# Queries of the first attention projected feature by row, rotated in two blocks of partitions

### What is the reference?

```python
q_lat = rmsnorm(hidden_states @ q_a_w, q_a_norm_w)          # rank 192
q = (q_lat @ q_b_w).reshape(b, s, H, QKD).transpose(0, 2, 1, 3)
q_nope, q_pe = (q[..., :NOPE], q[..., NOPE:])                # 128 and 64
kv_lat, k_pe = (ckv[..., :KV_RANK], ckv[..., KV_RANK:])      # 64 and 64
q_pe = rope_interleaved(q_pe, pos)
k_pe = rope_interleaved(k_pe[:, None, :, :], pos)
scores = (q_nope . k_nope + q_pe . k_pe) * QKD ** (-0.5)
scores = jnp.where(mask[:, None], scores, -jnp.inf)
attn = jax.nn.softmax(scores, axis=-1)
out = (attn . v) @ o_w
```

### What does the change do?

Queries are projected with the weights stationary, so features stand on partitions and 256 queries (a whole sequence) on columns; a unit is two heads of one sequence, and 128 units replace 128 steps. The query transposes and the query's split are gone, and the odd scores are plain 32-bit products of unsplit queries and keys. Even and odd rotated features are put into two blocks of 32 partitions by reordering the weights, and the rotation becomes three VectorE operations of 512 elements on 64, 32 and 32 partitions, with an add on 64 partitions by GpSimd. Projections run three units ahead in three PSUM banks, queries have two buffers, and keys are kept once, unsplit. The parts of the folded weights are written with stride, and the key rotation swaps halves.

```diff
     qh0 = sb(attn, "qh0", [P, NT, P], F32R)
     ql0 = sb(attn, "ql0", [P, NT, P], F32R)
     q1s = sb(attn, "q1s", [P, NT, P], F32R)
     latk = sb(attn, "latk", [P, NT, P])
-    kT = sb(attn, "kT", [P, B, P])
-    kTh = sb(attn, "kTh", [P, NT, P], F32R)
-    kTl = sb(attn, "kTl", [P, NT, P], F32R)
+    kT = sb(attn, "kT", [P, NT, P])
...
-    qtok = [sb(work, f"qtok{i}", [P, HC, P]) for i in range(2)]
-    r1 = [sb(work, f"r1{i}", [P, HC, ROPE]) for i in range(2)]
-    r2 = [sb(work, f"r2{i}", [P, HC, ROPE]) for i in range(2)]
-    qT = sb(work, "qT", [P, HC, P])
-    qTh = sb(work, "qTh", [P, HC, P], F32R)
-    qTl = sb(work, "qTl", [P, HC, P], F32R)
+    r1 = [sb(work, f"r1{i}", [P, 2, S]) for i in range(2)]
+    r2 = [sb(work, f"r2{i}", [P, 2, S]) for i in range(2)]
+    qT = [sb(work, f"qT{i}", [P, HC, S]) for i in range(2)]
...
     def tensor_attention():
 
-        def q_project(i):
-            c, t = divmod(i, NT)
+        def q_project(u):
+            p, hp = divmod(u, 2)
+            c, b = divmod(p, B)
             w = c % 2
-            if t == 0:
+            if b == 0 and hp == 0:
                 pe.wait_ge(sem("fold_q"), 2 * c + 2)
                 pe.wait_ge(sem("fold_pe"), 2 * c + 2)
-            if i >= 2:
-                pe.wait_ge(sem("q_abs"), i - 1)
-            bank = PS[:, QB + i % 2, :]
-            pe.matmul(bank, qh0[:, t, :], Wh0[w][:], start=True, stop=False)
-            pe.matmul(bank, qh0[:, t, :], Wl0[w][:], start=False, stop=False)
-            pe.matmul(bank, ql0[:, t, :], Wh0[w][:], start=False, stop=False)
-            pe.matmul(bank, q1s[:, t, :], Wh1[w][:], start=False, stop=False)
-            pe.matmul(bank, q1s[:, t, :], Wl1[w][:], start=False, stop=True).then_inc(sem("qproj"), 1)
-
-        def q_transpose(i):
-            pe.wait_ge(sem("q_abs"), i + 1)
-            pe.wait_ge(sem("q_pe"), i + 1)
-            for h in range(HC):
-                m = pe.transpose(PS[:, QTB, h * P:(h + 1) * P], qtok[i % 2][:, h, :], ident[:])
-            m.then_inc(sem("qtrans"), 1)
+            if u >= 3:
+                pe.wait_ge(sem("q_abs"), u - 2)
+                pe.wait_ge(sem("q_turned"), u - 2)
+            hi, lo, rest = (q[:, 2 * b:2 * b + 2, :].rearrange("p a n -> p (a n)") for q in (qh0, ql0, q1s))
+            for h in (2 * hp, 2 * hp + 1):
+                out_ = PS[:, QB + u % 3, h % 2 * S:(h % 2 + 1) * S]
+                cols = slice(h * P, (h + 1) * P)
+                pe.matmul(out_, Wh0[w][:, cols], hi, start=True, stop=False)
+                pe.matmul(out_, Wl0[w][:, cols], hi, start=False, stop=False)
+                pe.matmul(out_, Wh0[w][:, cols], lo, start=False, stop=False)
+                pe.matmul(out_, Wh1[w][:, cols], rest, start=False, stop=False)
+                m = pe.matmul(out_, Wl1[w][:, cols], rest, start=False, stop=True)
+            m.then_inc(sem("qproj"), 1)
 
         def scores(i):
             t = i % NT
             b, j = divmod(t, 2)
             nk = P * (j + 1)
-            pe.wait_ge(sem("qT"), i + 1)
+            pe.wait_ge(sem("q_abs"), i // 2 * 2 + 2)
+            pe.wait_ge(sem("q_pe"), i // 2 * 2 + 2)
+            if i:
+                pe.wait_ge(sem("masked"), i)
             bank = PS[:, SB_:SB_ + 2, :].rearrange("p a (h n) -> p (a h) n", h=2)
-            kh, kl = (k[:, 2 * b:2 * b + 2, :].rearrange("p a n -> p (a n)") for k in (kTh, kTl))
+            keys = kT[:, 2 * b:2 * b + j + 1, :].rearrange("p a n -> p (a n)")
             for h in range(HC):
-                if j:
-                    pe.matmul(bank[:, h, 0:nk], qTh[:, h, :], kh, start=True, stop=False)
-                    pe.matmul(bank[:, h, 0:nk], qTh[:, h, :], kl, start=False, stop=False)
-                    m = pe.matmul(bank[:, h, 0:nk], qTl[:, h, :], kh, start=False, stop=True)
-                else:
-                    m = pe.matmul(bank[:, h, 0:nk], qT[:, h, :], kT[:, b, :], start=True, stop=True)
+                m = pe.matmul(bank[:, h, 0:nk], qT[i // 2 % 2][:, h, j * P:(j + 1) * P], keys, start=True, stop=True)
             m.then_inc(sem("scores"), 1)
...
-        for i in range(2):
-            q_project(i)
-        q_transpose(0)
+        for u in range(3):
+            q_project(u)
...
-            if i + 1 < N:
-                q_transpose(i + 1)
-            if i + 2 < N:
-                q_project(i + 2)
+            if i + 3 < N:
+                q_project(i + 3)
...
             act.activation(q1s[0:HALF, t, :], PS[0:HALF, LB, 2 * P:3 * P], ACT.Copy)
-            if t % 2 == 0:
-                act.activation(kT[:, t // 2, :], PS[:, LB, P:2 * P], ACT.Copy)
-            act.activation(kTh[:, t, :], PS[:, LB, P:2 * P], ACT.Copy).then_inc(sem("kTh"), 1)
+            act.activation(kT[:, t, :], PS[:, LB, P:2 * P], ACT.Copy).then_inc(sem("kT"), 1)
...
-        def q_latent(i):
-            act.wait_ge(sem("r2"), i + 1)
-            act.activation(qtok[i % 2][:, :, 0:KVR], PS[:, QB + i % 2, 0:256].rearrange("p (h n) -> p h n", h=HC),
-                           ACT.Copy).then_inc(sem("q_abs"), 1)
-
-        def q_transposed(i):
-            if i % 2 == 0:
-                return
-            act.wait_ge(sem("qtrans"), i + 1)
-            act.activation(qTh[:], PS[:, QTB, :].rearrange("p (h n) -> p h n", h=HC), ACT.Copy).then_inc(sem("qTh"), 1)
+        def q_latent(u):
+            p, hp = divmod(u, 2)
+            act.wait_ge(sem("qproj"), u + 1)
+            if p >= 2:
+                act.wait_ge(sem("scores"), 2 * p - 2)
+            act.activation(qT[p % 2][0:KVR, 2 * hp:2 * hp + 2, :],
+                           PS[0:KVR, QB + u % 3, :].rearrange("p (h n) -> p h n", h=2), ACT.Copy).then_inc(sem("q_abs"), 1)
...
             dve.tensor_tensor(ql0[:, t, :], bank[:, 0:P], qh0[:, t, :].bitcast(F32), ALU.subtract)
-            dve.tensor_tensor(kTl[:, t, :], bank[:, P:2 * P], kTh[:, t, :].bitcast(F32), ALU.subtract)
             dve.wait_ge(sem("qtmp"), t + 1)
...
-        def rotate(i):
-            j = (i % NT) % 2
-            dve.wait_ge(sem("qproj"), i + 1)
-            qp = pairs(PS[:, QB + i % 2, 256:512], HC)
-            cb = pairs(rc[:, j, :], 1).broadcast_to([P, HC, ROPE // 2, 2])
-            sb_ = pairs(rs[:, j, :], 1).broadcast_to([P, HC, ROPE // 2, 2])
-            dve.tensor_tensor(r1[i % 2][:].rearrange("p h (i two) -> p h i two", two=2), qp, cb, ALU.mult)
-            dve.tensor_tensor(r2[i % 2][:].rearrange("p h (i two) -> p h i two", two=2), qp[:, :, :, ::-1], sb_,
-                              ALU.mult).then_inc(sem("r2"), 1)
-
-        def q_transposed(i):
-            bank = PS[:, QTB, :].rearrange("p (h n) -> p h n", h=HC)
-            if i % 2:
-                dve.wait_ge(sem("qTh"), i // 2 + 1)
-                dve.tensor_tensor(qTl[:], bank, qTh[:].bitcast(F32), ALU.subtract).then_inc(sem("qT"), 1)
-            else:
-                dve.wait_ge(sem("qtrans"), i + 1)
-                dve.tensor_copy(qT[:], bank).then_inc(sem("qT"), 1)
+        def rotate(u):
+            dve.wait_ge(sem("qproj"), u + 1)
+            if u >= 2:
+                dve.wait_ge(sem("q_pe"), u - 1)
+            bank = PS[:, QB + u % 3, :].rearrange("p (h n) -> p h n", h=2)
+            cos, sin = (qrope[:, k, :].unsqueeze(1).broadcast_to([P, 2, S]) for k in range(2))
+            even, odd = slice(KVR, KVR + 32), slice(KVR + 32, P)
+            dve.tensor_tensor(r1[u % 2][KVR:P], bank[KVR:P], cos[KVR:P], ALU.mult)
+            dve.tensor_tensor(r2[u % 2][even], bank[odd], sin[odd], ALU.mult)
+            dve.tensor_tensor(r2[u % 2][odd], bank[even], sin[even], ALU.mult).then_inc(sem("q_turned"), 1)
...
-        def rotate(i):
-            pool.wait_ge(sem("r2"), i + 1)
-            pool.tensor_tensor(qtok[i % 2][:, :, KVR:P], r1[i % 2][:], r2[i % 2][:], ALU.add).then_inc(sem("q_pe"), 1)
+        def rotate(u):
+            p, hp = divmod(u, 2)
+            pool.wait_ge(sem("q_turned"), u + 1)
+            if p >= 2:
+                pool.wait_ge(sem("scores"), 2 * p - 2)
+            if u >= 4:
+                pool.wait_ge(sem("prob"), u - 3)
+            pool.tensor_tensor(qT[p % 2][KVR:P, 2 * hp:2 * hp + 2, :], r1[u % 2][KVR:P], r2[u % 2][KVR:P],
+                               ALU.add).then_inc(sem("q_pe"), 1)
 
         def divide(i):
             nk = P * (i % 2 + 1)
             pool.wait_ge(sem("rsum"), i + 1)
+            pool.wait_ge(sem("q_pe"), min(i + 4, N))
             p = prob[i % 3][:, :, 0:nk]
...
+    turn = np.concatenate([np.arange(0, ROPE, 2), np.arange(1, ROPE, 2)])
+    kv_a = g["L0_attn_kv_a_w"]
+    arrays["a1w"] = np.concatenate([g["L0_attn_q_a_w"], kv_a[:, :KVR], kv_a[:, KVR + turn]], axis=1)
```

More of the change, by code:

```diff
@@ L48 @@
 TOPK_STEPS = ROUNDS + 2
-TABLES = 9 * 16
+TABLES = 10 * 16
 HALF = QR - P
@@ L52, with halves, heads @@
 ADAPT = FM + 1
-def pairs(ap, n):
-    return ap.rearrange("p (h i two) -> p h i two", h=n, two=2)
+def halves(ap):
+    return ap.rearrange("p (two i) -> p two i", two=2)
+def heads(ap):
```

(49 more changed lines are left out.)

### What did one profiled run look like?

The page is one execution under the profiler, slowest core; times in us unless marked ns, Lnnn a source line. Parts: engine busy times, 40 slices in busy tenths (PEclk is TensorE's granted clock), DMA queues, the critical chain, the costliest instruction groups (busy, mean ns, idle before and its releaser), DMA issues.

```text
span 1922.1 us, 28406 instructions
## 1 busy us (share of the span) xinstructions
PE 1794.1 (93%) x9920; PEld 1339.0 (70%) x9920; DVE 1313.4 (68%) x3751; ACT 927.6 (48%) x2384; POOL 486.5 (25%) x435
## 2 busy tenths in 40 slices
PE   8989877999999999999999789999989999999986
PEld 7878766787888887878787456777765555555442
DVE  2888887666666666666678898788866565665642
ACT  2322224566566656666655555455524444434441
POOL 0000002333333333333344231101130221221223
PEclk9999989999999999999999999999998999999988
DMA  6000003101010101020000341010022222112200
GB/s 196 14 23 12 12 4 129 45 1 45 1 45 1 45 1 45 1 64 1 1 1 1 88 110 47 1 33 1 1 50 51 57 62 62 35 40 56 57 13 17
DMA packets 48057, 70.59 MB, mean 37 GB/s; under 512 B 7685, under 2 KB 28710, under 8 KB 47916
## 3 DMA queue, kind: packets, MB, share of 16 engines
q1 hardware_dynamic: 47916, 68.78, 12.4%
HBM read 45.13 MB, written 4.23 MB: 26 GB/s over the span
## 4 chain that ended last, share of the span: by engine, by line
PE 65%; DVE 13%; issue 3%; ACT 3%; POOL 1%; DMA 0%; DVEq 0%; SPq 0%; ACTq 0%; POOLq 0%
PE PS L428 4%; PE PS L417 4%; PE PS L691 3%; PE PS L405 3%; PE PS L712 3%; PE PS L721 3%; PE PS L614 3%; PE PS L443 3%; PE PS L680 3%; PE PS L445 3%; PE PS L444 3%; PE PS L659 3%; PE PS L389 3%; PE PS L529 2%; PE PS L530 2%
## 5 line engine op out<-in xcount | busy, mean ns | idle before, releaser
L1611 POOL TENSOR_TENSOR prob<-prob,rsum 128x512 f32<-128x512 f32 (+1 forms) x128 | 190.4, 1487 | 413.7 <-DVE rsum L1270 413.7
L877 ACT ACTIVATE prob<-prob,nmax 128x128 f32<-128x128 f32 (+1 forms) x512 | 225.2, 444 | 0.2 <-DVE nmax L1264 0.2
L1501 DVE TENSOR_REDUCE gmax<-PS 128x2 f32<-128x512 f32 x256 | 164.4, 684 | 76.0 <-PE PS L659 75.8
L1039 ACT ACTIVATE gp<-PS 128x512 f32<-128x512 f32 x256 | 138.8, 596 | 123.2 <-PE PS L680 123.1
L1585 POOL TENSOR_TENSOR rstd<-stat,minus_half 128x1 f32<-128x1 f32 x64 | 37.5, 585 | 625.2 <-DVE stat L1147 625.2
L1264 DVE CUSTOM_DVE_ANT_0 prob<-PS,mask 128x128 f32<-128x128 f32 (+1 forms) x512 | 151.8, 353 | 46.3 <-PE PS L403 44.5
L529 PE MATMUL PS<-x1h,ints 128*128 128x512 f32 x352 | 148.0, 420 | 17.5 <-ACT up L937 8.0
L863 ACT ACTIVATE qtok<-PS 128x256 f32<-128x256 f32 x128 | 49.3, 385 | 207.0 <-DVE r L1242 207.0
L884 ACT ACTIVATE pT<-PS 128x512 f32<-128x512 f32 (+1 forms) x128 | 103.9, 812 | 75.5 <-PE PS L417 73.8
L530 PE MATMUL PS<-x1l,ints 128*128 128x512 f32 x352 | 140.1, 398 | 0.0
L293 PE MATMUL PS<-XT,wq_i 128*128 128x128 f32 x1024 | 120.7, 278 | 0.0
(11 more groups left out here) (195 smaller groups left out, 4472.1 us busy)
## 6 DMA issues: line engine op xcount, KB each, us to landing
wt_o<-in_o_w SPq DMA_DIRECT2D x8, 1024.0 KB, 7.7
qs<-qhi SPq DMA_DIRECT2D x64, 128.0 KB, 2.4
packed<-in_qpack SPq DMA_DIRECT2D x33, 128.0 KB, 2.1
packed<-zeros SPq DMA_DIRECT2D x33, 128.0 KB, 3.0
XT<-in_xT SPq DMA_DIRECT2D x8, 512.0 KB, 3.7
wq_i<-in_wq_i SPq DMA_DIRECT2D x4, 1024.0 KB, 10.5
wt_qn<-in_qnT SPq DMA_DIRECT2D x8, 512.0 KB, 3.6
X<-in_x SPq DMA_DIRECT2D x4, 1024.0 KB, 8.7
```

The source lines that it names most:

```text
L877: ins = act.activation(p, p, ACT.Exp, bias=nmax[i % 3][:, h:h + 1], scale=-1.0, accum_out=psum_[i % 3][:, h:h + 1])
L1501: dve.tensor_reduce(gmax[t % 2][:, :, p2, g], PS[:, GS + a_, :].rearrange("p (h n) -> p h n", h=2), AX.X, ALU.max, negate=True).then_inc(s ...
L1611: pool.tensor_tensor(p, p, rsum[i % 3][:].unsqueeze(2).broadcast_to([P, HC, nk]), ALU.mult).then_inc(sem("prob"), 1)
```

### What were the times without the change?

| | |
|---|---|
| median of 3 runs | 1922.9 us (1921.71 to 1924.04) |
| profiled execution, its own time | 1923.45 us |
| its span | 1922.1 us, mean granted TensorE clock 0.975 |
| PE, DVE, ACT, POOL busy | 1794.1 (93%), 1313.4 (68%), 927.6 (48%), 486.5 us (25%) |
| DVE add of 128x512 out of PSUM (L1285) | 687 ns mean |
| DVE rotations, 128x256 (L1241, L1242) | 419 and 415 ns mean |
| DVE 128x512 copy and subtract (L1252, L1249) | 662 and 687 ns mean |
| PE busy in 312 to 324 and 324 to 336 us | 8.54 and 9.87 of 12 us |
| idle before the latent projection (L318), 60 to 300 us | 17.2 us, ended by DVE |

### What happened to the run time?

Faster: a run takes 1.6% less time than it did.

The changed kernel took 1892.8 us (median of 4 runs, 1889.97 to 1894.74) beside 1922.4 us for the kernel before; the ratio is 0.9844, with a 95% interval of 0.9828 to 0.9859. The profiled execution has a span of 1890.3 us, 31.8 us less than before, at a mean granted clock of 0.971 (0.975 before).

The account below looks back on a forecast made before the run. TensorE was taken to bound mid attention: 0.88 - 0.05 - 0.31 = 0.5 us a pair, about 27 us over 51 pairs, plus perhaps 4 us in the index stage, off the kernel before; 1893 us, range 1880 to 1912.

Parts of the forecast that it names:

- eight transposes a pair of steps go: Mid attention, TensorE: eight query transposes removed, 0.44 us for four, so 0.88 us a pair of steps.
- the 32-bit odd scores take back a third of that: Odd scores on TensorE: eight records take 1.73 us against 1.42 for twelve rounded matmuls, adding 0.31 us a pair.
- the projection costs the same: Query projection on TensorE: twenty matmuls of 256 columns take 2.37 us against 2.3 for ten of 512; nothing gained.
- the last head group gains nothing: Last head group, eight pairs: VectorE, at 10.0 us a pair plus 1.1, passes TensorE's 10.8; nothing gained.
- The step that failed: First five pairs of the attention: top-key selection loads VectorE, so nothing gained there.
- VectorE's added work: Attention, VectorE: two copies or subtracts and four rotations go, six operations of 512 elements come; about 1.1 us more a pair.
- the term of 4 us: Index stage: a copy and a subtract leave the chain before the next latent projection; perhaps 4 us over 16 row blocks.
- The way to the other side: Attention: the longer rotation chain idles TensorE about 0.7 us a pair, giving about 1936 us; chance of any slower result 0.09.

Follow-up runs that it names:

- the kernel without the swap: Changed kernel with the two 32-partition sine products replaced by one of 64 partitions that does not swap even and odd features; 1881.7 us.

### Why was the prediction right, and what in it was off?

The forecast was 1893 us and the measured time 1892.8. Its main steps held: eight transposes a pair of steps go, the 32-bit odd scores take back a third of that, the projection costs the same, and the last head group gains nothing. Several smaller terms were off, and they cancelled, so that the agreement to a fraction of a microsecond is luck. The step that failed is the one that gave the first five pairs of steps no gain, below.

**The main cause.** In mid attention TensorE issues without a gap, 100 us of 100, and the change takes eight transposes of queries out of each pair of steps: 0.87 us of 11.26. With eight transposes of a constant put back into the changed kernel, with nobody waiting for them, it took 1938.0 us instead of 1892.8. These 45 us match the gain of 29.6 us together with the 15.7 us that the 32-bit odd scores cost when they are put into the kernel before alone.

**What is given back.** The odd scores as one 32-bit product cost 1.73 us a pair against 1.42 for three rounded products. Two runs show it from both sides: done alone in the kernel before, it made that kernel 15.7 us slower (1938.8 us), and with three rounded products in its place the changed kernel took 1873.8 us, 19 us less, of which about 16 us are the odd scores (that kernel leaves out the remainders, so it is no complete kernel). The forecast priced it from products of the same shape in another stage, and the price was right to 0.01 us. Reading the mean duration of a record (379 ns each) would have given 3 us for eight; the distance between starts is what a busy engine pays.

**The projection.** Twenty matmuls of 256 columns for ten of 512 were forecast to gain or lose nothing, and the chains of waits show 2.40 us a pair (ten in 1.20) against 2.32 (five in 1.16). The forecast had put 0.05 us for this. Together: 0.87 less 0.31 less 0.08 is 0.48 us a pair. The pair went from 11.26 to 10.74, so 0.52; the other 0.04 us lie within the rounding of the rows and in the output projection.

**The last head group.** It was forecast to gain nothing, since VectorE does the layer norms there. A pair of steps is counted here from VectorE's first mask operation in one even step to that in the next. The seven pairs counted so in the last group took 79.2 us before and after. This chain of waits of the changed kernel shows why; apart from 0.01 to 0.04 us of issue between them every piece is VectorE's:

```profile
985.90 0.43 DVE X L1269
...
986.37 0.70 DVE r L1230
...
987.08 0.69 DVE r L1231
...
987.78 0.69 DVE r L1232
...
988.50 0.70 DVE X L1115
...
989.25 0.04 issue
989.29 0.71 DVE stat L1134
```

With one of the three rotation operations left out, this stretch fell to 74.0 us and TensorE was full again. The size of VectorE's added work was off: the forecast had 1.1 us a pair and so pairs of 11.1 us, but VectorE's busy time rose by 93.6 us over 64 pairs, 1.5 us each, and four of the pairs took 11.8 to 12.0. An operation of VectorE in the old rotation began before the one ahead of it had ended (0.34 us apart at 0.42 us each); the new ones do not (0.70 apart at 0.69). The zero came out even so, and that is luck: the first two pairs of the group, where no layer norm is due yet, gained 0.5 us each, the next four lost 2.2 us together, and the seventh, in which only one unit is still rotated, gained 1.1.

**The start of the attention.** The step that failed: the forecast gave the first five pairs no gain, because the top-key selection loads VectorE there. They gained 4.6 us (61.0 us instead of 65.6). VectorE had work but was not the limit in itself before; it was busy 47.65 of 66 us between 294 and 360 us. As the chain of waits shows it, the limit was the order: the copy of the transposed queries stood behind the selection in VectorE's program, TensorE's scores waited for the copy, and VectorE then waited for the scores. The chain of waits before the change:

```profile
301.72 0.49 DVE acc L1119 x2
302.21 0.08 DVE rsum L1270
302.30 0.59 DVE qT L1252
302.88 0.04 issue
302.93 1.17 PE PS L405 x8
```

Now the queries are ready steps earlier, and the same place in the changed kernel has no TensorE in the chain:

```profile
301.96 0.69 DVE r L1232
302.65 0.03 issue
302.68 0.29 DVE prob L1244
```

With the transposes' time put back these five pairs still took 59.9 us, so TensorE's time for them was not what had held this stretch. That it was the copy's place in the order is read from the chains; no run changed the order alone. Now VectorE's load is mostly the limit, as the forecast had said: with one rotation operation fewer 61.0 us fell to 56.2, of which about 3 us are the operation and 1.7 us a stretch of granted clock 0.50 in the changed kernel's third pair (15.08 us, where 13.42 were taken with the transposes put back, without such a stretch). The kernel before had one in its fourth pair, whose cost no run shows.

**The index stage and what follows it.** The forecast gave about 4 us, because a copy and a subtract leave the chain that the next latent projection waits for. VectorE's first mask operation, with which the attention's pairs begin, came only 1.6 us earlier, but the index stage itself gained more. VectorE's last operation of it ended at 281.50 us instead of 285.90. A block of 128 rows took 15.62 us instead of 15.81, or 16.03 instead of 16.24, about 3.0 us over the fifteen distances, and the same 0.2 us a block were gained by the kernel before with the 32-bit odd scores alone, which drops the same two operations. The idle time before the latent projection fell from 17.2 to 14.7 us. Another 1.7 us is luck of the clock: a block with a stretch of low clock in it took 17.93 us where 16.24 is the time without, and the kernel before had five such blocks, the changed one four. So the term of 4 us was 1 us too high.

Then 2.8 us were lost before the first mask, a term that the forecast did not have: from that last operation to the first mask 11.2 us passed instead of 8.4. The chain of waits of the changed kernel there:

```profile
288.60 0.70 DVE r L1232
289.30 0.07 issue
289.37 1.27 POOL qT L1587
290.64 0.14 issue
290.77 1.89 PE PS L402 x8
```

The first scores wait for the rotations of two units of 512 elements and for GpSimd's add of the second, and they ran at the low clock (1.89 us, against 1.17 in the kernel before). The overestimate of the index stage, the loss before the first mask, the gain of 4.6 us in the first pairs, the clock and a small loss behind the attention's last pair (0.9 us, not looked into) together moved the sum by only 1 or 2 us; several microseconds of error could as well have been seen.

**The way to the other side.** The forecast's way to a slower time, about 1936 us, was that the longer chain through three VectorE operations and GpSimd's add (1.27 us) would leave TensorE idle 0.7 us a pair. Mid attention shows no idle time on TensorE, so it did not happen there. Projecting three units ahead is what should cover the chain; no run projected fewer ahead, so this is argued and not shown. Before the first mask, where no earlier work covers it, the longer chain did cost time.

### What carries over to other kernels?

When an engine issues without a gap, price every instruction by the distance between starts of the same shape elsewhere in the same trace, and add up; here that gave a pair of steps to 0.02 us. Then ask of every stretch which engine would be the limit afterwards: the change moved 94 us onto VectorE, which cost nothing in the middle, and left about 8 us of possible gain at the two ends. When a stretch of a few pairs of steps differs by 2 us between two runs, look at its granted clock before explaining it. An engine with idle time can still hold the others up, if what they wait for stands late in its program.

### What did the runs show of the hardware?

Neighbours on VectorE did not overlap where their operands start at other partitions. Timeline of VectorE in the changed kernel, where the three read PSUM from partitions 64, 96 and 64, and the sum after them from 0:

```profile
974.39 0.69 DVE L1230 TENSOR_TENSOR r<-PS,qrope 64x512 f32<-64x512 f32 x1
975.10 0.69 DVE L1231 TENSOR_TENSOR r<-PS,qrope 32x512 f32<-32x512 f32 x1
975.80 0.69 DVE L1232 TENSOR_TENSOR r<-PS,qrope 32x512 f32<-32x512 f32 x1
976.53 0.69 DVE L1115 TENSOR_TENSOR X<-X,PS 128x512 f32<-128x512 f32 x1
```

They start 0.70 to 0.73 us apart. In the kernel without the swap, two neighbours read and write from the same partition 64, and the distance is 0.61 us; to the next, which starts at 0, it is 0.75:

```profile
972.53 0.69 DVE L1229 TENSOR_TENSOR r<-PS,qrope 64x512 f32<-64x512 f32 x1
973.14 0.69 DVE L1230 TENSOR_TENSOR r<-PS,qrope 64x512 f32<-64x512 f32 x1
973.89 0.69 DVE L1115 TENSOR_TENSOR X<-X,PS 128x512 f32<-128x512 f32 x1
```

The Trainium skill, in "VectorE: DVE Perf Modes", section "Two Vector instructions with no wait between them", says that an instruction with an input that starts in another group of 32 partitions than the last one read in that memory, or an output in another than the last one written there, starts only when all earlier ones have finished. The traces agree, with about 0.1 us lost each time. In the kernel before, where a subtract of 128x512 and the rotation behind it both start at partition 0, the distance is 0.61 us as well. No run here changed the start partition alone, so the cause rests on these traces and that section. The same rows show that 32 partitions cost VectorE as much as 128: 0.69 us for 512 elements.

A 32-bit product of 256 columns leaves two records 0.216 us apart, a rounded one a single record 0.118 us after the last; so a 32-bit product costs 0.43 us and three rounded ones 0.36. The Trainium skill, "FP8 and Floating Point Precision", section "TensorE Precision Notes", gives true FP32 four passes through the array; the traces agree as far as 0.43 is 3.7 times 0.118. The value products are an exception: also 32-bit and of 256 columns, but with 64 columns of weights, they stand 0.12 us apart in 1.45 us for twelve, about half. They alternate between the two halves of PSUM's partitions, and no run here tried them apart, so the reason stays open.

At the lower of TensorE's two clocks (granted clock 0.50, 1.2 GHz) the eight records of an odd step's scores took 3.08 us, at 1.00 they took 1.73. One such stretch cost 1.7 us where TensorE's work was on the chain of waits: 15.08 against 13.42 us in the third pair, 17.93 against 16.24 us in a block of 128 rows of the index stage.
